# Query projection by tokens and both key blocks ahead of the first scores, in a fused two-layer cross-attention kernel

### What is the reference?

```python
def proj(x, w, b):
    y = jnp.einsum('bsh,oh->bso', x, w) + b
    return y.reshape(B, -1, N_HEADS, KEY_SIZE).transpose(0, 2, 1, 3)   # 16 heads of 16
q = proj(_layernorm(x), wq, bq)      # 512 tokens of a batch, 256 features
k = proj(ctx_1024, wk, bk)
v = proj(ctx_1024, wv, bv)
scores = jnp.einsum('bhqd,bhkd->bhqk', q, k) / np.sqrt(KEY_SIZE)
scores = jnp.where(mask[:, None, :, :], scores, -1000000000.0)
attn = jax.nn.softmax(scores, axis=-1)
x = jnp.einsum('bhqk,bhkd->bhqd', attn, v)
...
return jnp.einsum('bsh,oh->bso', x, wo) + bo
```

### Which lines change?

The queries are projected with the tokens on the partitions: one matmul of ones with a diagonal of biases, then two matmuls of 256 columns. ScalarE copies the result four times side by side, and eight transposes put it into the banks that held it before. All of this stands ahead of the context in TensorE's order, with 10, 12 and 16 short filler matmuls of the tile `clock` between the steps. The load of `wq0` is issued before that of `wk0`. Both halves of the second key block now stand ahead of the first scores; the second of them uses the first half of the second score bank (`ps_s[:, 1, 0:512]`) instead of `ps_j`. The high copy of the value weights goes from GpSimd to ScalarE, and GpSimd splits a half of the late context before the low value weights. VectorE makes the low keys of the second block ahead of the first row maximum.

```diff
-CLOCK = (40, 72, 30, 60, 8)
+CLOCK = (40, 72, 30, 60, 10, 12, 16)
@@ banks and counts
-            return ps_s[:, 0, half * 512:(half + 1) * 512] if c == 0 else (ps_o, ps_j)[half][:, :]
+            if c == 0:
+                return ps_s[:, 0, half * 512:(half + 1) * 512]
+            return ps_s[:, 1, 0:512] if half else ps_o[:, :]
+
+        def keys_made0(c, half):
+
+            return 2 * c + half + 1
@@ SyncE
-            for name in ("x", "cols", "wk0", "wq0"):
+            for name in ("x", "cols", "wq0", "wk0"):
@@ GpSimd
-            pool.wait_ge(LD["wv0"], 16)
-            pool.tensor_scalar(wv0_hi[:, :, :], wv0_sb[:, :, :], 1.0, 0.0, ALU.mult, ALU.add).then_inc(G["wv0hi"], 1)
+            split(2)
             pool.wait_ge(G["wv0hi"], 1)
             pool.tensor_tensor(wv0_lo[:, :, :], wv0_sb[:, :, :], wv0_hi[:, :, :].bitcast(F32), ALU.subtract
                                ).then_inc(G["wv0lo"], 1)
+            split(3)
             pool.wait_ge(LD["mask"], 16)
             pool.tensor_scalar(mask_bias[:, :], mask_u8[:, :], -MASKED, MASKED, ALU.mult, ALU.add
                                ).then_inc(G["maskbias"], 1)
-            split(2)
-            split(3)
@@ TensorE
             def second_keys0(half):
-                keys, bank, name = slice(half * 512, (half + 1) * 512), keys_bank0(1, half), "oj"[half]
-                free(name)
-                former[name] = G["k0lo"], 3 + half
+                keys, bank = slice(half * 512, (half + 1) * 512), keys_bank0(1, half)
+                if half == 0:
+                    former["o"] = G["k0lo"], keys_made0(1, 0)
...
-                    pe.wait_ge(G["k0lo"], 2)
+                    pe.wait_ge(G["k0lo"], keys_made0(t, 1))
...
-            def bias_queries0(half):
-
-                bias = bq_sb[:, 4 * half:4 * half + 4].unsqueeze(2).to_broadcast([P, 4, P])
-                pe.matmul(ps_t[:, half, :].rearrange("p (n q) -> p n q", q=P), T["ident"][:, :], bias,
-                          start=True, stop=False, skip_group_check=True)
-
-            def project_queries0(half):
-
-                w = 2 * DIM0
-                for i in range(4):
-                    for c in range(DC):
-                        at = (4 * half + i) * w
-                        for r in range(P // w):
-                            mm = pe.matmul(ps_t[r * w:(r + 1) * w, half, i * P:(i + 1) * P],
-                                           wq0_sb[:, c, at:at + w], xnT[:, c, :],
-                                           start=False, stop=(c == DC - 1), skip_group_check=True)
-                mm.then_inc(G["q0"], 1)
+            def turn_queries0(half):
+                pe.wait_ge(G["q0four"], half + 1)
+                of = q0_four[:, 4 * half:4 * half + 4, :, :].rearrange("p n r d -> p (n r d)")
+                turn(ps_t[:, half, :], columns(of), T["ident"][:, :]).then_inc(G["q0"], 1)
...
-            pe.wait_ge(LD["cols"], 16)
-            for half in range(2):
-                bias_queries0(half)
-            raise_clock(CLOCK[4], ps_j[:, 0:P])
+            pe.wait_ge(G["ones"], 1)
+            pe.wait_ge(G["q0bias"], 1)
+            pe.matmul(ps_j[:, 0:D], ones[:, :], q0_bias[:, :, :].rearrange("p n d -> p (n d)"), start=True, stop=False)
+            raise_clock(CLOCK[4])
             pe.wait_ge(LD["wq0"], 16)
             pe.wait_ge(G["xnT"], 1)
-            project_queries0(0)
+            for c in range(DC):
+                mm = pe.matmul(ps_j[:, 0:D], xnT[:, c, :], wq0_sb[:, c, :], start=False, stop=(c == DC - 1))
+            mm.then_inc(G["q0tokens"], 1)
+            raise_clock(CLOCK[5], ps_o[:, 0:P])
+            for half in range(2):
+                turn_queries0(half)
+            raise_clock(CLOCK[6], ps_o[:, 0:P])
             pe.wait_ge(LD["wk0"], 16)
             first_keys0(0)
             first_keys0(1)
-            project_queries0(1)
             pe.wait_ge(G["wk0part"], 2)
             second_keys0(0)
             fill(L0, ("V", 0, 0))
+            second_keys0(1)
...
             def meanwhile0(t):
-                if t == 0:
-                    second_keys0(1)
                 if t == 1:
                     fill(L0, ("V", 0, 1))
@@ ScalarE
+            def copy_queries0(half):
+                act.wait_ge(G["q0tokens"], 1)
+                pairs = ps_j[:, half * P:(half + 1) * P].rearrange("p (n d) -> p n d", n=4)
+                act.activation(q0_four[:, 4 * half:4 * half + 4, :, :],
+                               pairs.unsqueeze(2).to_broadcast([P, 4, 4, 2 * DIM0]), ACT.Copy).then_inc(G["q0four"], 1)
...
+            for half in range(2):
+                copy_queries0(half)
+            act.wait_ge(LD["cols"], 16)
+            high_queries0(0)
             for i in range(2):
                 high_part(i)
-            act.wait_ge(LD["cols"], 16)
-            high_queries0(0)
             high_keys0(0, 0)
+            act.wait_ge(LD["wv0"], 16)
+            act.activation(wv0_hi[:, :, :], wv0_sb[:, :, :], ACT.Copy).then_inc(G["wv0hi"], 1)
             high_keys0(0, 1)
             high_queries0(1)
             high_keys0(1, 0)
             take_values0(0)
+            high_keys0(1, 1)
             exponentials(L0, 0)
-            high_keys0(1, 1)
             take_values0(1)
@@ VectorE
                     maxima(L0, t)
-                    if t < 2:
-                        low_keys0(1, t)
...
+            w = 2 * DIM0
+            dve.tensor_tensor(q0_bias[:, :, :], T["ident"][0:w, 0:w].unsqueeze(1).to_broadcast([w, PAIRS, w]),
+                              bq_sb[0:w, :].unsqueeze(2).to_broadcast([w, PAIRS, w]), ALU.mult
+                              ).then_inc(G["q0bias"], 1)
...
+            low_queries0(0)
             for i in range(DC):
                 raw, hi, lo = part_tiles(i)
                 dve.wait_ge(G["parthi"], i + 1)
                 dve.tensor_tensor(lo, raw, hi.bitcast(F32), ALU.subtract).then_inc(G["ctxlo"], 1)
-            dve.wait_ge(LD["cols"], 16)
-            low_queries0(0)
             low_keys0(0, 0)
             low_keys0(0, 1)
             low_queries0(1)
+            low_keys0(1, 0)
+            low_keys0(1, 1)
```

More of the change, by code:

```diff
@@ L166, in build @@
         with ExitStack() as here:
-            sb("before_ctxT", [P, 2, SK], stack=here)
+            ones = sb("ones", [2 * DIM0, P], stack=here)
+            q0_bias = sb("q0_bias", [2 * DIM0, PAIRS, 2 * DIM0], stack=here)
+            sb("before_ctxT", [P, 2 * SK - 3 * P], stack=here)
             ctx = sb("ctxT", [P, DC, SK], stack=here)
@@ L184, in build @@
         with ExitStack() as here:
+            q0_four = sb("q0_four", [P, PAIRS, 4, 2 * DIM0], stack=here)
             wk0_hi = sb("wk0_hi", [P, DC, P], F32R, here)
@@ L251, in build @@
         G = {n: sem("s_" + n) for n in (
-            "warm", "clock", "wk0part", "wv0hi", "wv0lo", "maskbias", "zeroed", "identbf", "tanh", "var", "sd", "xn", "xnT", "dve",
+            "warm", "clock", "ones", "q0bias", "q0tokens", "q0four", "wk0part", "wv0hi", "wv0lo", "maskbias", "zeroed", "identbf", "tanh", "var", "sd", "xn", "xnT", "dve",
             "k0", "k0hi", "k0lo", "q0", "q0hi", "q0lo", "v0act", "v0dve",
@@ L376, in _ @@
                     load("w_tern")
-                sp.wait_ge(G["k0hi"], 2 * c + 2)
+                sp.wait_ge(G["k0hi"], keys_made0(c, 1))
                 for i in range(P // w):
@@ L381, in _ @@
                         if src is k0_lo:
-                            sp.wait_ge(G["k0lo"], 2 * c + 2)
+                            sp.wait_ge(G["k0lo"], keys_made0(c, 1))
                         sp.dma_start(k0[at:at + w, p, :].bitcast(F32),
@@ L408, in _ @@
             pool.memset(warm[:, :], 1.0).then_inc(G["warm"], 1)
+            pool.memset(ones[:, :], 1.0).then_inc(G["ones"], 1)
             pool.memset(v0[:, :, :, :], 0.0).then_inc(G["zeroed"], 1)
@@ L940, in high_keys0 @@
             def high_keys0(c, half):
-                act.wait_ge(G["k0"], 2 * c + half + 1)
+                act.wait_ge(G["k0"], keys_made0(c, half))
                 keys = slice(half * 512, (half + 1) * 512)
@@ L1244, in low_keys0 @@
             def low_keys0(c, half):
-                dve.wait_ge(G["k0hi"], 2 * c + half + 1)
+                dve.wait_ge(G["k0hi"], keys_made0(c, half))
                 keys = slice(half * 512, (half + 1) * 512)
@@ L1304, in _ @@
             layernorm()
+            dve.wait_ge(LD["ident"], 16)
+            dve.wait_ge(LD["cols"], 16)
+            w = 2 * DIM0
+            dve.tensor_tensor(q0_bias[:, :, :], T["ident"][0:w, 0:w].unsqueeze(1).to_broadcast([w, PAIRS, w]),
+                              bq_sb[0:w, :].unsqueeze(2).to_broadcast([w, PAIRS, w]), ALU.mult
+                              ).then_inc(G["q0bias"], 1)
             dve.wait_ge(LD["wk0"], 16)
```

### What did one profiled run look like?

The page is one execution under the profiler, slowest core; times in us unless marked ns, Lnnn a source line. Parts: engine busy times, 40 slices in busy tenths (PEclk is TensorE's granted clock), DMA queues, the critical chain, the costliest instruction groups (busy, mean ns, idle before and its releaser), DMA issues.

```text
span 185.7 us, 4482 instructions; the slowest of 8 cores (183.7 to 185.7 us)
## 1 busy us (share of the span) xinstructions
PE 175.8 (95%) x1786; PEld 146.7 (79%) x1786; DVE 141.8 (76%) x321; ACT 118.7 (64%) x208; POOL 58.0 (31%) x68
## 2 busy tenths in 40 slices
PE   7989999999979999999999999999999999987793
PEld 7647789777757788978888898978879798785682
DVE  3246798988897987876649999586848998795992
ACT  5264589989956056469567577584955697386440
POOL 8039200006364920000000744627143394300000
PEclk9999999999999999999999999999999999999999
DMA  3863869999669600000000000000003200000000
GB/s 65 191 214 86 197 97 245 229 315 311 229 182 254 245 0 4 0 4 0 0 2 4 0 0 5 0 0 4 2 0 127 102 2 4 0 4 0 0 4 28
DMA packets 4452, 14.65 MB, mean 79 GB/s; under 512 B 848, under 2 KB 1360, under 8 KB 3536
## 3 DMA queue, kind: packets, MB, share of 16 engines
q1 hardware_dynamic: 4288, 14.30, 28.4%
q10 hardware_dynamic: 144, 0.07, 0.1%
HBM read 11.09 MB, written 0.13 MB: 60 GB/s over the span
## 4 chain that ended last, share of the span: by engine, by line
PE 71%; DVE 16%; DMA 4%; issue 4%; ACT 3%; SPq 1%; DVEq 0%
PE ps_t L557 11%; PE ps_o L669 10%; PE ps_j L540 8%; PE ps_s L618 7%; DMA t_ctxT<-ctxT_dram 4%; PE ps_s L551 4%; PE ps_s L600 3%; PE ps_t L551 3%; PE ps_s L540 3%; PE ps_j L551 2%; DVE t_probs L1158 2%; PE ps_s L725 2%; PE ps_t L835 2%; PE ps_s L860 2%; PE ps_o L540 2%
## 5 line engine op out<-in xcount | busy, mean ns | idle before, releaser
L918 ACT ACTIVATE t_probs<-t_probs,t_negmax 128x1024 f32<-128x1024 f32 x32 | 36.8, 1150 | 14.4 <-DVE t_negmax L1158 14.0
L930 ACT ACTIVATE t_pt<-ps_t 128x512 f32<-128x512 f32 x49 | 27.3, 595 | 5.0 <-PE ps_t L557 4.7
L557 PE MATMUL ps_t<-t_ident,t_probs 128*128 128x128 f32 x224 | 30.0, 274 | 0.4 <-DVE t_pt L1178 0.4
L557 PEld LDWEIGHTS ps_t<-t_ident,t_probs 128*128 128x128 f32 x224 | 25.6, 140 | 4.6 <-issue 1.0
L456 POOL TENSOR_SCALAR t_rec_wide<-t_rec 128x128 f32<-128x128 f32 x12 | 5.1, 424 | 56.7 <-DVE t_rec L1165 26.0
L669 PE MATMUL ps_o<-t_pt,t_v 128*64 128x128 f32 (+1 forms) x416 | 21.5, 277 | 0.9 <-ACT t_pt L930 0.9
L1158 DVE CUSTOM_DVE_ANT_0 t_probs<-ps_s,t_mask_bias 128x1024 f32<-128x1024 f32 x16 | 19.4, 1220 | 3.3 <-PE ps_s L600 3.1
L669 PEld LDWEIGHTS ps_o<-t_pt,t_v 128*64 128x64 f32 (+1 forms) x416 | 16.6, 124 | 5.5 <-issue 2.9
L1158 DVE CUSTOM_DVE_ANT_0 t_probs<-ps_s,t_fside 128x1024 f32<-128x1024 f32 x16 | 19.4, 1217 | 1.9 <-PE ps_s L618 1.8
L483 POOL TENSOR_TENSOR t_w_fp<-t_w_fp,t_wblk 128x512 bf16<-128x512 bf16 x12 | 12.7, 1057 | 24.1 <-DVE t_w_fp L1400 24.1
L750 PE MATMUL ps_t<-t_clock 128*128 128x128 bf16 x218 | 14.9, 236 | 2.8 <-POOL t_clock L407 1.0
(11 more groups left out here) (270 smaller groups left out, 434.0 us busy)
## 6 DMA issues: line engine op xcount, KB each, us to landing
t_w_raw<-w_ff_dram SPq DMA_DIRECT2D x3, 1024.0 KB, 10.9
t_k<-t_k_hi SPq DMA_DIRECT2D x16, 128.0 KB, 4.4
t_ctxT<-ctxT_dram SPq DMA_DIRECT2D x2, 512.0 KB, 8.7
t_k<-t_k_lo SPq DMA_DIRECT2D x8, 128.0 KB, 4.7
t_wk<-wk_dram SPq DMA_DIRECT2D x1, 1024.0 KB, 9.6
t_wq<-wq_dram SPq DMA_DIRECT2D x1, 1024.0 KB, 8.3
t_wv<-wv_dram SPq DMA_DIRECT2D x1, 1024.0 KB, 11.9
t_wp<-wp_dram SPq DMA_DIRECT2D x1, 1024.0 KB, 6.7
```

The source lines that it names most:

```text
L557: mm = pe.transpose(bank[:, i * P:(i + 1) * P], piece, eye)
L918: act.activation(probs[:, t % NB, :], probs[:, t % NB, :], ACT.Exp, scale=-1.0, bias=negmax[:, n, t:t + 1], accum_out=den[:, n, t:t + 1]). ...
L930: act.activation(pt[:, g % 2, t % L.side, chunks, :].rearrange("p c q -> p (c q)"), turn_bank(L, t, half)[0], ACT.Copy).then_inc(s["copyac ...
```

### How long did it take before?

| Quantity | Value |
|---|---|
| Median of 3 runs (lowest to highest) | 187.14 us (186.38 to 187.18) |
| The profiled execution | 187.56 us, span of its slowest core 185.7 us |
| Spans of the 8 cores | 183.7 to 185.7 us |
| Granted clock of TensorE, core 5 | 1.000 |
| TensorE matmul busy (PE) | 175.8 us, 95% of the span |
| VectorE busy (DVE) | 141.8 us, 76% |
| ScalarE busy (ACT) | 118.7 us, 64% |
| GpSimd busy (POOL) | 58.0 us, 31% |
| Chain that ended last, by engine | PE 71%, DVE 16%, DMA 4%, issue 4%, ACT 3% |
| One row maximum of layer 0 (L1158), mean | 1220 ns |
| One high copy of keys of layer 0 (L943) | 0.69 us |

### What happened to the run time?

The edit cost 0.61% of the run time.

The changed kernel takes 188.01 us (median of 20 runs) against 186.85 us before (20 runs). The ratio is 1.0061, 95% interval 1.0045 to 1.0077: slower by 0.6%, where 0.4% faster was forecast.

The account below looks back on a forecast made before the run. TensorE's chain from context landing to first turned probabilities (14.70 to 24.80 us) was taken as the bound: of 1.89 us removed, 0.7 survive after added waits and carry to the end, giving 186.4 us, range 185.4 to 187.5.

Parts of the forecast that it names:

- What TensorE saves: Between context landing and first turned probabilities: 1.89 us of query projection removed, some 0.7 survive, the rest becomes a wait.
- The waits for the high copy and low part before the second scores: After the second keys end at 19.6 us, high copy (0.69) and low part (0.75) hold second scores until 21.1.
- That the front fits before the context lands: Ahead of first keys: projection, turnings, copies and fillers take under 5 us after 5.2 us, before context at about 11.
- GpSimd's reordering: Late context split (1.27 us) precedes low value weights, which end at 16.55 instead of 15.89 us; TensorE waits 0.25 us.
- That the rest follows: Behind the first turning: VectorE's low parts leave its maxima, so the later order carries the 0.7 us to the end.
- the rival forecast: VectorE's maxima set the pace at once; their 0.87 us later start reaches the end, 188.0 us; slower by over 0.5%: 0.14.

### Why was the prediction wrong?

The forecast was 186.4 us, a gain of 0.7 us, for a kernel that took 188.01 us against 186.85.

**Main cause.** The new front, which is TensorE's work ahead of the first keys, keeps it busy longer than the context takes to land. In the kernel before, five of eight cores began the first keys as soon as their query projection ended, at 9.70 to 10.47 us; only three waited for the context, until 10.8 to 11.2 us. Their mean was 10.39 us. In the changed kernel bias, 10 short fillers, projection, 12 fillers, turnings and 16 fillers end at 10.6 to 11.15 us on a core at full pace, and at 12.56 and 13.04 us on one whose TensorE stays at its lower level (1.2 GHz) until about 10 us; the mean is 11.02 us. So 0.63 us of the 0.72 us that the cores save on average behind that point is lost ahead of it. Of the eight cores, one was at half pace in each of the two profiled executions of the changed kernel, and it was the slowest both times (185.7 and 186.6 us). The time follows the slowest core. Over 27 executions of the changed kernel the slowest core took 186.0 us or more in 15; of the kernel before it did in 1 of 18, on the chip where both were timed side by side. There the mean over all cores rose by only 0.13 us (184.42 to 184.55), and the mean of the slowest by 0.6 us (185.15 to 185.78).

With 26 fillers less the kernel took 186.85 us on one chip, and 187.15 us on another, where the unedited changed kernel took 187.76 and the kernel before 186.97: the loss is nearly gone, but the forecast gain is not there, since these first keys, from 9.2 us on, are followed by 13.4 to 14.2 us up to the first turned probabilities. The slowest core reached 186.0 us in 1 of 14 executions. With the fillers doubled it took 189.65 us on a third chip, where the kernel before took 187.31. So the front's length moves the time both ways, and a slowest core at half pace is seen in both profiles; that such cores make up the whole of the 0.6% is not shown. The gap of 187.15 to 187.76 us alone has overlapping intervals, and of the 1.9 us that doubling cost only 0.6 us lay in the front.

**What TensorE saves.** The time from first keys to first turned probabilities was to fall. Forecast: of 1.89 us of removed projection 0.7 survive, the rest turning into waits. At this point the forecast was too low: on the four of eight cores where TensorE sets the pace, that time fell from 13.64 to 12.37 us, so 1.27 us survive. The second keys were put at 1.59 us a half and took 1.39 and 1.40. The waits for the high copy and low part before the second scores (0.70 and 0.76 us) came as forecast.

**That the front fits before the context lands.** This step failed. The forecast had the new front take under 5 us behind the normalised tokens at 5.2 us, done before the context lands at about 11 us. From the turning of the tokens to the first keys it took 5.5 us on a core at full pace (5.45 to 10.97 us) and 7.3 us on the slowest core (5.43 to 12.72 us). The forecast took the landing from one core, the slowest of the profile before (11.03 us), and the fillers as free because they filled a wait there. On the other cores there was no wait to fill. The forecast also put no price on the lower level of TensorE, at which the same ten fillers and projection take 1.18 and 1.81 us instead of 0.67 and 0.92.

**GpSimd's reordering.** Forecast: the low value weights end at 16.55 us and TensorE waits 0.25 us. On core 0 of the profile after they ended at 16.8 us, and the values waited for them from about 16.0 us. Four cores of eight waited so, for 0.5 to 0.9 us, and took 13.2 to 13.6 us from first keys to first turning, not 12.4: most of what the removed projection gave was lost there. The context split was put at 1.27 us and took 1.69, with VectorE's split of the early half (2.07 us for two instead of 1.29) beside it for a part of that time. With GpSimd's order of before put back, a core with the same late landing gained 0.5 us and the kernel took 187.65 us on the chip where fewer fillers gave 186.85: a real cost, but not the one that made the slowest core of the profiles of the changed kernel.

**That the rest follows.** The forecast had the earlier first turning carried to the end, with VectorE's row maxima not setting the pace. They did not: on core 1 the first maximum started 0.85 us later than on core 0 of the kernel before, and the third 0.48 us earlier. A shift of the front was carried on: core 2, whose first keys were 2.54 us later than on that core and saved 1.27 us behind them, was 1.25 us behind at the third maximum and at each one up to the twelfth. (Their spans differ by 1.8 us, so another 0.5 us came later.) This step was right, and so the rival forecast (VectorE's later start carried to the end, 188.0 us) hit the time by another mechanism than the one at work.

**What wasn't seen at all.** The first scores need keys that DMA stacks, and the way there (first keys, high copy, low part, three transfers) takes 8.15 us from the start of the first keys, and more where a transfer is slow. With the query half of the change alone (keys, GpSimd's splits and VectorE's low keys in the order of before), TensorE went idle for 1.0 to 2.6 us in front of the first scores, and the kernel took 188.83 us, against 186.97 before. Removing 1.89 us of work from that stretch could give only the difference to 8.4 us by itself. The whole change also moves the second half of the second keys, 1.40 us, into this gap, and took 187.76 us on the same chip; so the two halves of the change belong together.

Left open: what decides whether a core comes up to the upper level at 6 or at 10 us. Through the whole projection 6 of 64 cores were at half pace in the eight profiles of kernels with the new front and its bias matmul of 32 rows, and one more in part. There was none among 16 in the two with 128 rows, and none among 8 in the one profile of the kernel before. But with 128 rows the times stayed high (187.54 and 188.67 us): the slowest core of each profile waited for stacked keys, of which one transfer took 4.4 and 4.1 us to land instead of 2.4. So the rows of that matmul are not shown to be what costs, and half pace is not the only thing that makes a slow core.

### What carries over to other kernels?

Ask of every wait whether all cores have it: fillers and work put into a wait that only the slowest profiled core shows push back the next step on the others by their full length, even where a later wait takes a part of it up, and the time is the maximum over cores, so a step that is rarely long matters more than its mean. Before taking work off an engine, follow the other conditions of the instruction behind it (here a DMA chain of 8.15 us beside 8.4 us of work), and have something ready to fill what opens. Price serial work on TensorE at the start of a kernel at both of its levels.

### What did the runs show of the hardware?

- The same 40 short matmuls at the start leave TensorE at its lower level for 4 us longer on some cores: ten fillers took 1.18 us there and 0.67 us on the others, with a granted clock of 1.00 in the record of both.
- After an idle stretch of 2.55 us ahead of the first scores the granted clock of that core was 0.50 for the next two microseconds, and a group of six matmuls of 512 columns took 2.40 us instead of 1.38 us. In the same kernel with a wider bias matmul it was 0.50 after 1.71 us and stayed at 1.00 after 2.69 us on another core, so the length of the idle stretch alone doesn't tell.
- Splits on VectorE and GpSimd stretch each other when they coincide: two splits on VectorE took 1.29 us alone and up to 3.21 us, one on GpSimd 1.27 and 1.7 us.
- A transfer of 32 rows of stacked keys usually lands 2.4 us after its issue; single ones took 4.1 and 4.4 us, and the first scores of those cores waited for them.
